# A fused graph-attention block: first heads scored in pairs from two row strips, and three small jobs in other places

**Trace summary.** One profiled execution on the slowest core, in us unless ns is written; L12 is line 12 of the kernel. 1 busy time (PEld: TensorE's weight loads), 2 busy tenths in 40 slices (PEclk: granted clock), 3 DMA queues, 4 the chain that ended last, 5 costly groups with the idle time before them and its releaser, 6 DMA issues.

```text
span 877.7 us, 19641 instructions
## 1 busy us (share of the span) xinstructions
PE 864.9 (99%) x6472; PEld 743.2 (85%) x6472; DVE 666.2 (76%) x2203; ACT 590.8 (67%) x1575; POOL 521.6 (59%) x791
## 2 busy tenths in 40 slices
PE   8998999999999999999999999999999999999998
PEld 8876688888988878898887988888798888889897
DVE  4468798787968868697886969778696977869653
ACT  4376877675867767686775767668586766858611
POOL 4467765665756566575556747566574656647542
PEclk9799999999999999999999999999999999999999
DMA  6437363716355272535627254461725437062100
GB/s 186 103 94 177 92 157 89 183 50 154 70 144 128 71 184 57 145 88 126 146 55 182 71 144 92 113 159 50 185 48 148 115 93 179 26 162 56 49 25 25
DMA packets 76932, 96.99 MB, mean 110 GB/s; under 512 B 17952, under 2 KB 44832, under 8 KB 76832
## 3 DMA queue, kind: packets, MB, share of 16 engines
q1 hardware_dynamic: 75872, 94.93, 43.8%
q10 hardware_dynamic: 960, 0.80, 0.3%
HBM read 22.29 MB, written 8.39 MB: 35 GB/s over the span
## 4 chain that ended last, share of the span: by engine, by line
PE 92%; DVE 3%; POOL 1%; SPq 1%; DMA 1%; issue 1%; ACT 0%; DVEq 0%; POOLq 0%
PE dense L386 40%; PE dense L468 18%; PE pt_bank L432 13%; PE score_bank L417 7%; PE pv_bank L451 7%; PE dense L488 2%; PE dense L479 1%; PE pt_bank L468 1%; PE score_bank L408 1%; SPq L264 1%; PE score_bank L468 1%; POOL probs L1001 1%; PE pv_bank L367 1%; DMA norm<-in_x 0%; PE dense L374 0%
## 5 line engine op out<-in xcount | busy, mean ns | idle before, releaser
L1001 POOL TENSOR_SCALAR probs<-probs,row_inv 128x256 f32<-128x256 f32 x512 | 247.5, 497 | 206.9 <-DVE row_inv L774 204.0
L633 ACT ACTIVATE probs<-probs,neg_max 128x256 f32<-128x256 f32 x512 | 256.1, 503 | 46.7 <-DVE neg_max L768 43.5
L768 DVE CUSTOM_DVE_ANT_0 probs<-score_bank,mask_add 128x256 f32<-128x256 f32 x512 | 194.6, 416 | 62.6 <-PE score_bank L417 49.3
L1057 POOL TENSOR_TENSOR hid_lo<-hidden,hid_hi 128x512 fp32r<-128x512 f32 x80 | 107.3, 1348 | 103.8 <-DVE hid_hi L850 103.8
L432 PE MATMUL pt_bank<-ident,probs 128*128 128x128 f32 x1024 | 157.2, 276 | 2.8 <-POOL probs L1001 1.5
L644 ACT COPY probs_t<-pt_bank 128x512 f32<-128x512 f32 x160 | 93.9, 587 | 91.6 <-PE pt_bank L432 90.3
L850 DVE CAST hid_hi<-hidden 128x512 fp32r<-128x512 f32 x128 | 85.1, 675 | 71.7 <-ACT hidden L691 70.8
L432 PEld LDWEIGHTS pt_bank<-ident,probs 128*128 128x128 f32 x1024 | 118.9, 141 | 22.3 <-issue 7.5
L468 PE MATMUL dense<-w_hi,hid_hi 128*128 128x256 f32 x448 | 134.9, 301 | 0.0
L691 ACT ACTIVATE hidden<-dense,b_col 128x512 f32<-128x512 f32 x128 | 84.9, 688 | 74.3 <-PE dense L386 73.4
L468 PE MATMUL dense<-w_hi,hid_lo 128*128 128x256 f32 x448 | 125.6, 280 | 0.0
(11 more groups left out here) (124 smaller groups left out, 1841.2 us busy)
## 6 DMA issues: line engine op xcount, KB each, us to landing
stack<-proj SPq DMA_DIRECT2D x496, 128.0 KB, 2.5
norm<-in_x SPq DMA_DIRECT2D x16, 512.0 KB, 3.9
x_mid<-in_x SPq DMA_DIRECT2D x32, 256.0 KB, 2.9
out<-x_mid SPq DMA_DIRECT2D x32, 256.0 KB, 2.5
adj_u<-in_adj SPq DMA_DIRECT2D x16, 128.0 KB, 2.5
x_mid<-in_w SPq DMA_DIRECT2D x1, 1024.0 KB, 8.9
hidden<-in_w SPq DMA_DIRECT2D x1, 512.0 KB, 10.5
x_mid<-in_w SPq DMA_DIRECT2D x1, 512.0 KB, 5.2
```

The lines of the kernel that those rows point to most:

```text
L633: nc.scalar.activation(probs[:, t % 4, q, :], probs[:, t % 4, q, :], ACT.Exp, bias=neg_max[:, t, q:q + 1], scale=-1.0, accum_out=row_sum[: ...
L768: nc.vector.tensor_tensor_reduce(probs[:, t % 4, q, :], score_bank[t % 2][:, S * q:S * q + S], mask_add[:, QT * b + q, :], -SCALE, HUGE, A ...
L1001: last = nc.gpsimd.tensor_scalar(probs[:, t % 4, q, :], probs[:, t % 4, q, :], row_inv[:, t, q:q + 1], 1.0, ALU.mult, ALU.mult)
L1057: nc.gpsimd.tensor_tensor(hid_lo[:, f, :], hidden[:, f % HIDDEN_RING, :], hid_hi[:, f, :].bitcast(F32), ALU.subtract).then_inc(hid_lo_by_p ...
```

**Starting point.**

| | before |
|---|---|
| three runs, us | 882.9, 893.01, 878.76 (median 882.9) |
| profiled execution, us | 879.5 |
| its span, us | 877.7 |
| mean granted TensorE clock | 0.994 |
| TensorE busy | 864.9 us (99%) |
| VectorE, ScalarE, GpSimd busy | 76%, 67%, 59% |
| chain that ended last | TensorE 92%, VectorE 3% |

**Computes.**

```python
nx = layernorm(x, ln1_g, ln1_b)                       # x: (32, 256, 256)
q, k, v = ((nx @ W + b).reshape(B, S, 8, 32) for W, b in ((Wq, bq), (Wk, bk), (Wv, bv)))
scores = einsum('bqhd,bkhd->bhqk', q, k) / sqrt(32)
attn = softmax(where(adj[:, None], scores, -1e9), axis=-1)
x = x + einsum('bhqk,bkhd->bqhd', attn, v).reshape(B, S, 256) @ Wo + bo
nx = layernorm(x, ln2_g, ln2_b)
out = x + gelu(nx @ W1 + b1) @ W2 + b2                # W1: 256 x 1024, W2: 1024 x 256
```

**Change tried.** Group 0's first eight heads are scored by first_scores(t), which issues the products of heads t and t+1 alternately, from two strips of 32 rows into the two score banks. It is called for head 0 in round 0 and at steps 1, 3 and 5 of round 1. W1's offset products of blocks 0 to 3 move from steps 1 and 2 of round 1 to steps 8 and 12 of round 0. Wv's low part is computed by VectorE in step 0 of round 1, no longer in step 12 of round 0. Statistics for the LayerNorm of group 1 move from the end of round 0 to steps 2 and 3 of round 1, and its turning by TensorE from step 5 to step 6. Some identity products are left out: those of step 12 in round 0 and of steps 7 to 9 in round 1; at step 8 of round 0 there are fewer.

```diff
--- before.py
+++ after.py
@@ -233,7 +233,7 @@
         def ln1_slot(j):
 
 
-            return 5 if j == 1 else 7
+            return 6 if j == 1 else 7
 
         def qk_slot(j):
 
@@ -398,19 +398,6 @@
                 g = t % 4
                 h = 4 * c + g
                 wait(pe, max_ready, 2 * (STEPS * a + t - 1))
-                if (a, c) == (0, 0):
-
-                    if t == 0:
-                        wait_read(pe, 0, "QK0")
-                        wait_read(pe, 0, "QK1")
-                    for q in range(QT):
-                        for r, (of_q, of_k) in enumerate(PARTS):
-                            last = pe.matmul(score_bank[t % 2][:, S * q:S * q + S],
-                                             proj[HD * g:HD * g + HD, 0, of_q, S * b + P * q:S * b + P * q + P],
-                                             proj[HD * g:HD * g + HD, 0, of_k, S * b:S * b + S], start=(r == 0),
-                                             stop=(r == 3))
-                    last.then_inc(scores_ready, 1)
-                    return
                 if t in (0, 2, 8, 10):
                     wait(pe, stacked[h // 2], stack_count(h // 2, a + 1))
                 for q in range(QT):
@@ -418,6 +405,24 @@
                                      stack[:, 0, h, S * b + P * q:S * b + P * q + P],
                                      stack[:, 1, h, S * b:S * b + S], start=True, stop=True)
                 last.then_inc(scores_ready, 1)
+
+            def first_scores(t):
+
+
+                b = t // 4
+                if t == 0:
+                    wait_read(pe, 0, "QK0")
+                    wait_read(pe, 0, "QK1")
+                wait(pe, max_ready, 2 * t)
+                for q in range(QT):
+                    for r, (of_q, of_k) in enumerate(PARTS):
+                        for g in (t % 4, t % 4 + 1):
+                            last = pe.matmul(score_bank[g % 2][:, S * q:S * q + S],
+                                             proj[HD * g:HD * g + HD, 0, of_q, S * b + P * q:S * b + P * q + P],
+                                             proj[HD * g:HD * g + HD, 0, of_k, S * b:S * b + S], start=(r == 0),
+                                             stop=(r == 3))
+                            if q == QT - 1 and r == 3:
+                                last.then_inc(scores_ready, 1)
 
             def turn(j, t):
                 a = j - 1
@@ -553,8 +558,10 @@
                 if plan.has(j, 0) and t - ln1_slot(j) in (0, 1):
                     turn_norm1(j, t - ln1_slot(j))
                 if j == 0 and t == 8:
-                    stay_warm(score_bank[1], WARMING // 2)
-                if j == 1 and 4 <= t < 10:
+                    stay_warm(score_bank[1], WARMING // 4)
+                    pe.wait_ge(qk_bias_ready, 1)
+                    beta_product(pv_bank, "w1", H, BE2, b1_mm, (0, 1))
+                if j == 1 and 4 <= t < 7:
                     wait_read(pe, 0, "QK2")
                     stay_warm(dense[1], WARMING // 4)
                 if plan.has(j, 0) and t in (14, 15):
@@ -572,16 +579,17 @@
             def body(j):
                 now, attends, before = plan.has(j, 0), plan.has(j, 1), plan.has(j, 2)
                 for t in range(STEPS):
-                    if attends and 2 <= t + 1 < STEPS:
+                    if j == 1 and t in (1, 3, 5):
+                        first_scores(t + 1)
+                    elif attends and 2 <= t + 1 < STEPS and (j > 1 or t > 6):
                         scores(j - 1, t + 1)
                     if j == 0 and t == 12:
                         beta_product(pt_bank[0], "wv", 0, BE1, bv_mm)
-                        stay_warm(score_bank[1], WARMING // 3)
-                        scores(0, 0)
-                        scores(0, 1)
+                        beta_product(pv_bank, "w1", H, BE2, b1_mm, (2, 3))
+                        first_scores(0)
                     if j == 1 and t == 4:
                         fold_v_offset()
-                    if j == 1 and t in (1, 2, 3, 4):
+                    if j == 1 and t in (3, 4):
                         beta_product(pv_bank, "w1", H, BE2, b1_mm, range(2 * (t - 1), 2 * t))
                     dense_first(j, t)
                     if j == 1 and t == 2:
@@ -880,7 +888,6 @@
                     if j == 0 and t == 12:
                         maxima(0, 0)
                         maxima(0, 1)
-                        split_weight("wv")
                     if j == 1 and t == 1:
                         dve.wait_ge(bv_mm, 1)
                         nc.vector.tensor_tensor(bv_col[:], pt_bank[0][:, 0:KC], cols[:, BV:BV + KC],
@@ -888,13 +895,18 @@
                         dve.wait_ge(bv_ready, 1)
                         nc.vector.tensor_copy(bv_wide[:], bv_col[:].unsqueeze(2).broadcast_to([P, KC, P])
                                               ).then_inc(bv_spread, 1)
-                    if plan.has(j, -1) and t in (12, 13):
+                    if j == 1 and t in (2, 3):
+                        ln1_statistics(1, 2 * (t - 2))
+                        ln1_statistics(1, 2 * (t - 2) + 1)
+                    if j > 0 and plan.has(j, -1) and t in (12, 13):
                         ln1_statistics(j + 1, 2 * (t - 12))
                         ln1_statistics(j + 1, 2 * (t - 12) + 1)
                     if last and t == 14:
                         add_mlp(j, 1)
                     if j == 1 and t in (0, 1):
                         split_proj(0, 2 + t)
+                    if j == 1 and t == 0:
+                        split_weight("wv")
                     if now and j > 0 and t == 15:
                         split_proj(j, 2)
                     if attends and t >= 2:
@@ -1024,6 +1036,8 @@
                         ln2_deviation(j, t - 2)
                     if j == 1 and t in (0, 1):
                         lower_w1(1, t)
+                    if j == 1 and t == 3:
+                        ln1_deviation(1)
                     if j == 1 and t == 5:
                         split_wo()
                     if j == 1 and t in (8, 11):
@@ -1049,7 +1063,7 @@
                     pool.wait_ge(scores_ready, 1)
                     lower_w1(0, 0)
                     lower_w1(0, 1)
-                if plan.has(j, -1):
+                if j > 0 and plan.has(j, -1):
                     ln1_deviation(j + 1)
                 for f in range(FC):
                     if before and f not in HID_LO_BY_DVE:
```

**Predicted.** TensorE was taken to bound the kernel, busy for 99% of the span. Terms of -4 (pairs), -3 (clock), -0.5 (fillers) and +2.5 (waits) gave -5 us, from a level near 880 to 875.5 us, range 868 to 884.

**After the run.** Change in run time: -0.82%.

| | before | changed |
|---|---|---|
| median, us | 882.71 | 875.58 |
| lowest to highest, us | 878.76 to 893.13 | 873.26 to 877.98 |
| executions | 18 | 18 |
| profiled execution, us (span) | 879.5 (877.7) | 877.4 (875.6) |
| TensorE busy, us | 864.9 | 859.3 |

The ratio is 0.9918, with a 95% interval of 0.9896 to 0.9940: faster by 0.8%, clear of the noise. The two profiled executions lie only 2.1 us apart and the medians 7.1 us. The profile of before was one of its shortest executions, that of after the longest but one, so their difference is not that of the kernels; the single steps can still be read from them. Executions more than 1.5% above the fastest of their kernel (three of the 18 before in this table, five of 25 of the kernel before and two of twelve with its fillers out in the next) count in the medians, but not in the ratios and the means.

The account below looks back on a forecast made before the run.

Parts of the forecast that it names:

- the level of before: Whole kernel before the change: earlier times had their middle at 882.9 us, but its undisturbed level was taken near 880.
- the clock's gain: 28.1 to about 38.5 us: the fall to half clock is avoided or shortened (chance 0.6), worth 3 us on average.
- VectorE's waits: First heads: TensorE waits for VectorE about 1.5 us before value products and 1 us before next pairs; 2.5 us lost.
- the first term: First eight heads' score products: two row strips working at the same time halve about 9.5 us, saving 4 to 4.5.
- Taking out fillers keeps 0.5 us.: Later steps: eighteen identity products, 1.8 us, leave; ScalarE sets the pace at steps 7 to 9, so perhaps 0.5 kept.
- its other side: First heads: strips take turns, VectorE waits stay, thinner filling lowers the clock earlier or again for 10 us; near 888 us.

Follow-up runs that it names:

- strips in turn: Changed kernel with each call issuing all sixteen products of one head before the other head's, so the strips do not alternate; median 876.7 us, ratio 0.9921.

**Why the prediction was right, and where its steps were off.**

The prediction was 875.5 us, between 868 and 884; the changed kernel took 875.6. It put the level of before near 880 us, while its median was 882.7, and the gain at 5 us, while it was 7.1. That the two misses cancel is luck, and so is it that two of its terms do, the clock's gain and VectorE's waits. What held is the first term, the paired scores, and most of the gain is theirs.

**What made the kernel faster.** Joining the first heads' score products two heads to a call and alternating them between two strips, first of all. With this part of the change alone the kernel took 874.0 us, a ratio of 0.991 to the kernel before, and the whole change has 0.992. Multiplied by their granted clock, to leave out what the clock cost, the mean times are 875.0 us before (876.1 on a second chip), 871.3 with the pairs alone and 869.6 with the whole change. Of these 5.4 us the pairs give 3.7. The other 1.7 (uncertain by about 1 us, as the changed kernel's chip is not on record) come from what else the change has: putting its fillers back takes 0.9 us of it, and the rest, of the places of the offset products, of Wv's split and of the statistics, was not tried by itself. The clock's part of the time shows no change by these means: 5.9 us before (6.4 on the second chip) and 6.0 after. The 0.6 to 1.7 us between the 5.4 to 6.5 at full clock and the 7.1 of the medians are not attributed; they may be the clock's, as the clocks of the before kernel's executions beside the changed one are not on record.

**"Paired scores save 4 to 4.5 us."** Right for TensorE's queue: the 64 products took 10.2 us before (some at the lower clock; 9.0 with every lone call at 1.21 us and the first double one at 1.76) and 4.9 after. But the reason was half right. The prediction divided 1.21 us by eight and took that as the price of a product. Two heads in one call with no alternation took 1.8 us, not 2.4; the kernel before has one such call, its first, of 1.76 us, and it was not read that way. With all calls joined and not alternating the 64 products took 7.1 us. About half of the queue's gain is a cost paid once for each call of light products among full ones, half is the strips' working together. At full clock joining gave 1.9 us (874.2 against 876.1 on the same chip), alternating another 1.1 (undone in the changed kernel) to 1.8 (added to the joined calls). And the 3.7 us of both are a little less than the 4.1 taken off the queue. In the changed kernel alternating gave less than it took off the queue, and a part of the difference may be the wait of 0.64 us for maxima, which is absent with the strips in turn. That strips work at the same time agrees with the Trainium skill, page "TensorEngine Tiling (Array Packing)", section "Key Properties", by which different tiles can load and multiply in parallel: here sixteen alternating products took the 1.21 us of eight.

**"The fall of the clock at 28 us is avoided or shortened, worth 3 us."** This step named the wrong thing to watch. The long fall did go, but three others came in the profile after (from about 14, 25 and 35 us, at 1.2 GHz), and its mean clock was 0.992, no better than the 0.994 before. The prediction held 4.2 us of light products in one stretch responsible; the second fall came behind 3.0 us of them (21.38 to 24.34 us), the third behind 2.1 us (32.76 to 34.82). In the means the clock cost as much after as before, 6.0 us beside 5.9 and 6.4; the term was 0 to 0.4 us by them and not 3. With all 25 executions of the kernel before counted, its loss is 8.0 us and the term 2.0. The pairs alone did lower that cost, to 2.4 us, and the change's thinner filling raised it again. Why the pairs alone lowered it stays open: joined and not alternating they lost 6.2 us.

**"Taking out fillers keeps 0.5 us."** The sign failed. The prediction priced the 18 products left out of the later steps and not the 16 of the first round. With all the change's identity products put back, the kernel took 871.9 us and not 875.6. Their absence saved 0.9 us at full clock (2.2 when they alone are taken out of the kernel before) and cost 4.7 us by the clock (3.3 there). So the fillers were worth more than their place in the queue, and the change would be faster with them, by 3.7 us in the medians and by 1.5 us in the ratios to the kernel before. The prediction had this mechanism only as its other side, "thinner filling makes the clock fall earlier"; it happened, and what it cost was about what the pairs had gained by the clock. The two kernels, with fillers and without, were timed in different sets; the granted clocks, 0.9985 and 0.9932 in the mean, bear the difference out, and so does the changed kernel with its strips in turn and without fillers, which in the same set as the 871.9 took 876.7 us at a mean clock of 0.9944.

**"VectorE's new work costs TensorE 2.5 us of waits."** It was 0.6 us. In the profile after, Wv's split ended at 29.8 us and the value products began at 30.0, right behind the second pair's; the pair at 32.8 us waited 0.64 us for maxima. The split did not delay them, as it was done while TensorE still computed queries, keys and the second pair. Even in the kernel with the fillers back, at full clock throughout, that wait was 0.6 us.

**The level of before.** Three launches seen ahead had their median at 882.9 us, 0.2 us from the 882.7 of eighteen; the prediction leaned instead on the one profile of 879.5 us, at a mean clock of 0.994. Executions of the same kernel ran from 875.2 us at 0.999 to 888.0 at 0.984. One execution of a kernel whose clock falls at its start says little of its median.

**What to carry to other kernels.**

Split each execution's time by its mean granted clock before comparing: work taken out of TensorE's queue and time lost to a low clock move separately, and here a part of the change that saved 0.9 us of the one lost 4.7 us of the other (estimates, from six executions of the one kernel and 18 of the other). Filler products beside light stretches are to be judged by the clock over several executions, not by their place in a full queue. Join light products (32 rows) into few long calls and alternate their strips; each lone call between full products spent about half of its 1.14 us on what a longer call pays once.

**What the runs showed of the hardware.**

A VectorE operation with two operands in SBUF that runs beside long GpSimd operations took up to three times as long (2.60 us and not 0.88), and which engine suffers changes from profile to profile at the same instructions. The timelines of VectorE and GpSimd (start us, us), first before and then after:

```profile
9.66 0.88 DVE L743 SCALAR_TENSOR_TENSOR wq_lo<-probs,cols,wq_hi 128x256 fp32r<-128x256 f32 x2
10.45 0.88 DVE L743 SCALAR_TENSOR_TENSOR wk_lo<-probs,cols,wk_hi 128x256 fp32r<-128x256 f32 x2
...
9.84 2.40 POOL L1044 TENSOR_SCALAR mask_add<-adj_u 128x1024 f32<-128x1024 uint8 x1 [1.58 <-DVE norm L838]
12.33 2.23 POOL L959 TENSOR_SCALAR probs_t<-x_mid,cols 128x1024 f32<-128x1024 f32 x2
```

```profile
10.00 1.65 DVE L751 SCALAR_TENSOR_TENSOR wq_lo<-probs,cols,wq_hi 128x256 fp32r<-128x256 f32 x2
11.57 2.59 DVE L751 SCALAR_TENSOR_TENSOR wk_lo<-probs,cols,wk_hi 128x256 fp32r<-128x256 f32 x2
...
10.17 1.21 POOL L1058 TENSOR_SCALAR mask_add<-adj_u 128x1024 f32<-128x1024 uint8 x1 [1.58 <-DVE norm L846]
11.48 2.41 POOL L971 TENSOR_SCALAR probs_t<-x_mid,cols 128x1024 f32<-128x1024 f32 x2
```

Each row of VectorE is a weight's two splits. Where GpSimd's mask took 2.40 us, those of wq and of wk beside it took 0.88 each. Where the mask took 1.21 us, those of wq beside it took 1.65; those of wk, by then beside GpSimd's next operations, took 2.59, and qk_bias behind them came 2.8 us later. Of the eight profiles four are of each kind (wk's splits took 1.65 to 2.60 in the second), with kernels that differ nowhere ahead of this point on these two engines. The Trainium skill, page "GPSIMD Engine Reference", section "Specifications", says that GpSimd shares its SBUF interfaces with VectorE and contends with operations that have two SBUF inputs; the rows agree with a contention, as the one engine was slow when the other was fast. In the changed kernel the late qk_bias left TensorE idle for 2.39 us, ahead of the clock's first fall. That it caused the fall wasn't tested by a run, and two profiles speak against so simple a link: with the strips in turn the clock fell at 14 us although qk_bias was early, and with the pairs joined but not alternating TensorE idled 3.50 us and the granted clock stayed at 1.00, the higher level of 2.4 GHz. Of the latter, TensorE's next product (start us, us), and the windows around the idle time:

```profile
16.16 0.48 PE L386 MATMUL dense<-norm_hi,wq_hi 128*128 128x512 f32 x1 [3.50 <-DVE norm_lo L801]
```

```profile
14.00:16.00 2.00, 0.00 (x0) 0.00 (x0) 1.35 (x4) 1.84 (x3) 0.00 (x0) 1.00 0.31 108
16.00:18.00 2.00, 1.84 (x8) 1.55 (x9) 0.06 (x1) 0.44 (x2) 0.00 (x0) 1.00 0.04 8
```

In the kernel before it was the other way round: the clock fell at 28 us with TensorE busy without a gap. Across these profiles neither an idle gap nor its absence tells by itself whether the clock falls.
